# A spectral layer's forward transform: four buffers for the fp16 parts and a looser order between the engines

**Profiler page.** How to read it: one execution, slowest core, us unless ns; L and a number is a source line. 1 busy time by engine, 2 the same in 40 slices (tenths; PEclk the granted TensorE clock), 3 DMA queues, 4 the chain that set the end, 5 groups by cost and what they waited for, 6 DMA issues and landing times. The chain is left out here.

```text
span 4847.5 us, 126300 instructions
## 1 busy us (share of the span) xinstructions
PE 4411.3 (91%) x43186; PEld 2810.0 (58%) x43186; DVE 3693.8 (76%) x5717; ACT 2549.6 (53%) x4890; POOL 1718.5 (35%) x1963
## 2 busy tenths in 40 slices
PE   4999999999999999999999999995777667899999
PEld 2555555555555554555555545554666567788887
DVE  5777877778777787787877777777888798665555
ACT  2666656566666565666666556664777300233333
POOL 4455454554545545455454554543000000000000
PEclk9999999999999999999999999997999887899999
DMA  5867667676676766766767667678888899799999
GB/s 141 198 150 181 167 150 190 147 184 167 151 183 168 169 169 149 180 169 165 181 152 186 156 157 186 151 186 257 312 302 312 206 183 185 278 408 408 411 411 393
DMA packets 730988, 1042.28 MB, mean 215 GB/s; under 512 B 149184, under 2 KB 612832, under 8 KB 680928
## 3 DMA queue, kind: packets, MB, share of 16 engines
q1 hardware_dynamic: 658064, 1011.11, 74.9%
q10 hardware_dynamic: 72784, 29.63, 2.5%
HBM read 746.67 MB, written 293.88 MB: 215 GB/s over the span
## 5 line engine op out<-in xcount | busy, mean ns | idle before, releaser
L350 PE MATMUL bank<-ring_B,w_now 128*64 128x512 f16 (+1 forms) x14283 | 3100.7, 378 | 86.9 <-DVE ring_B L292 61.2
L350 PE MATMUL bank<-ring_A,w_now 128*64 128x512 f16 (+1 forms) x14283 | 3100.7, 378 | 0.0
L350 PEld LDWEIGHTS bank<-ring_B,w_now 128*64 128x64 f16 x14283 | 1551.9, 110 | 1530.1 <-issue 81.6
L350 PEld LDWEIGHTS bank<-ring_A,w_now 128*64 128x64 f16 x14283 | 1551.8, 110 | 3.5
L288 ACT COPY ring_B<-ring_A 64x516 f32<-64x516 f32 x1059 | 657.8, 621 | 943.0 <-DVE ring_A L574 912.1
L574 DVE SCALAR_TENSOR_TENSOR ring_A<-bank,ring_A 128x512 f16<-128x512 f32 (+1 forms) x1027 | 700.6, 682 | 468.0 <-ACT ring_A L418 448.6
L418 ACT ACTIVATE ring_A<-bank 128x512 f16<-128x512 f32 (+1 forms) x1027 | 601.9, 586 | 278.7 <-PE bank L350 276.9
L728 POOL TENSOR_TENSOR ring_A<-xn,ring_A 128x512 f16<-128x512 f32 x515 | 586.1, 1138 | 94.6 <-POOL xn L726 93.0
L1421 DVE SCALAR_TENSOR_TENSOR i_ot<-i_ob,i_bias_bc,i_xt 128x512 f32<-128x512 f32 x512 | 365.7, 748 | 281.5 <-DMA i_xt<-x 170.2
L1365 PE MATMUL i_ob<-i_back,i_u 128*128 128x256 f32 x2048 | 528.0, 380 | 5.0 <-DVE i_ot L1421 5.0
L290 ACT COPY ring_B<-ring_A 64x516 f32<-64x516 f32 x705 | 438.4, 622 | 8.1
(11 more groups left out here) (161 smaller groups left out, 5068.9 us busy)
## 6 DMA issues: line engine op xcount, KB each, us to landing
f_xt<-x SPq DMA_DIRECT2D x128, 1024.0 KB, 6.8
i_xt<-x SPq DMA_DIRECT2D x128, 1024.0 KB, 16.0
out<-i_ot SPq DMA_DIRECT2D x128, 1024.0 KB, 14.2
st_in_A<-in_x SPq DMA_DIRECT2D x65, 1024.0 KB, 7.3
st_in_B<-in_x SPq DMA_DIRECT2D x65, 1024.0 KB, 7.8
x_in_A<-in_x SPq DMA_DIRECT2D x324, 192.0 KB, 3.9
res_A<-in_x SPq DMA_DIRECT2D x324, 192.0 KB, 5.2
res_B<-in_x SPq DMA_DIRECT2D x324, 192.0 KB, 5.0
```

The source lines that it names most:

```text
L350: last = nc.tensor.matmul(dst[64 * half:64 * half + 64, 0:nb * IMG], w_now[n][:, w, 64 * dx:64 * dx + 64], r[side][:, kind, s0:s0 + nb, dx ...
```

**Old kernel.**

| | us |
|---|---|
| median of 3 runs | 4859.74 (4851.97 to 4865.74) |
| the profiled execution's own time | 4849.25 |
| its span, first to last instruction | 4847.5 |
| busy over the span: TensorE, VectorE, ScalarE, GpSimd | 4411.3, 3693.8, 2549.6, 1718.5 |
| granted TensorE clock, mean over the span | 0.966 |

**Reference program.**

```python
x = x + _L0_conv_ref(_gn(x), ...)
# layer 1: v = _gn(x)
X  = dht2d(v)                      # fft2, real minus imaginary part
Xr = flip_periodic(X)
Xc, Xrc = X[..., 96:160, 96:160], Xr[..., 96:160, 96:160]
total = einsum('bixy,ioxy->boxy', (Xc + Xrc) * 0.5, weight) \
      + einsum('bixy,ioxy->boxy', (Xc - Xrc) * 0.5, flip_periodic(weight))
x = x + dht2d(pad(total), is_inverse=True) + bias
```

**Patch.**

`xh` and `xl` get four buffers instead of two, `scale_now` two instead of one, and one semaphore per kind of event takes the place of one per buffer. ScalarE works three groups ahead (`hi(g + 3)`, then `take_f(g - 1)`), VectorE two (`lo(g + 2)`, then `take_y(g)`), and TensorE runs `over_w` one group behind `over_h`. The scale of the next sample is taken at group 2, and ScalarE waits for it at group 5. The sample loops of VectorE and ScalarE hold two samples, so that the scale's buffer is a constant, and the last two samples stand behind them written out. TensorE's last sample is written out as well. SyncE's loads wait for the same `lo` as before, counted on one semaphore. ScalarE's wait for two x tiles ahead of the weights' DMAs is gone. The instructions and their shapes are the same. The core of the diff:

```diff
-        scale_now = sb("scale_now", [P, C])
+        scale_now = [sb(f"scale_now{i}", [P, C]) for i in range(2)]
...
-        xh = [sb(f"xh{i}", [P, 4, 2 * IMG], f16) for i in range(2)]
-        xl = [sb(f"xl{i}", [P, 4, 2 * IMG], f16) for i in range(2)]
+        xh = [sb(f"xh{i}", [P, 4, 2 * IMG], f16) for i in range(NX)]
+        xl = [sb(f"xl{i}", [P, 4, 2 * IMG], f16) for i in range(NX)]
...
# SyncE
-                sp.wait_ge(lo_ready[g % 2], 2 * (g // 2 - 1))
+                sp.wait_ge(lo_ready, 2 * (g - NX) + 2)
                 load(0, g)
...
# TensorE
-            with pe.Fori(0, S) as s:
-                with pe.Fori(0, 4) as i:
-                    n = pe.snap(s * 4 + i)
-                    over_h(0, n)
-                    over_h(1, n)
-                    over_w(0, n)
-                    over_w(1, n)
...
+            def two(n, g, ahead=True):
+                over_h(g + 1, n + 1)
+                over_w(g, n)
+                if ahead:
+                    over_h(g + 2, n + 2)
+                over_w(g + 1, n + 1)
+
+            over_h(0, 0)
+            with pe.Fori(0, S - 1) as s:
+                with pe.Fori(0, 2) as i:
+                    n = pe.snap(s * 8 + i * 4)
+                    two(n, 0)
+                    two(pe.snap(n + 2), 2)
+                middle(s)
+            n = (S - 1) * 8
+            for g in (0, 2, 4, 6):
+                two(n + g, g, g < 6)
+            middle(S - 1)
...
# VectorE
-            def sample(s, last):
-                for p in range(4):
-                    n = dve.snap(s * 4 + p) if not isinstance(s, int) else s * 4 + p
-                    ahead = not (last and p == 3)
-                    nx, gx = n + 1, 2 * ((p + 1) % 4)
-                    take_y(2 * p, n, s)
-                    if ahead:
-                        lo(gx, 0, nx)
-                    take_y(2 * p + 1, n, s)
-                    if ahead:
-                        lo(gx, 1, nx)
-                        lo(gx + 1, 0, nx)
-                        lo(gx + 1, 1, nx)
-                    if p == 2 and not last:
-                        for buf in range(2):
-                            dve.wait_ge(lo_ready[buf], s * 8 + 8)
-                        take_scale(dve.snap(s + 1))
+            def sample(s, even, last):
+                snap = (lambda v: v) if isinstance(s, int) else dve.snap
+                n0 = snap(s * 8)
+                for g in range(8):
+                    if g == 2 and not last:
+                        take_scale(snap(s + 1), 1 - even)
+                    if g < 6 or not last:
+                        for j in range(2):
+                            lo((g + 2) % 8, j, n0 + (g + 2), even if g < 6 else 1 - even)
+                    take_y(g, n0 + g, s)
...
# ScalarE
                 act.wait_ge(x_here[g % NX], use * 16)
-                act.wait_ge(y_ps[g % 2], n + 1)
+                act.wait_ge(y_ps, n + 1)
...
-                for p in range(4):
-                    n = snap(s * 4 + p)
-                    if not (last and p == 3):
-                        if p == 3:
-                            act.wait_ge(now_ready, s + 2)
-                        for buf in range(2):
-                            g = 2 * ((p + 1) % 4) + buf
-                            hi(g, n + 1, s * 2 + ((p + 1) // 2 + 1))
-                    for buf in range(2):
-                        take_f(2 * p + buf, n, s)
-                    if p % 2:
-                        store(p // 2, n, s)
+                n0 = snap(s * 8)
+                for g in range(9):
+                    if g == 5 and not last:
+                        act.wait_ge(now_ready, s + 2)
+                    if g < 5 or g < 8 and not last:
+                        hi((g + 3) % 8, n0 + (g + 3), s * 2 + ((g + 3) // 4 + 1), even if g < 5 else 1 - even)
+                    if g:
+                        take_f(g - 1, n0 + (g - 1), s)
+                    if g in (4, 8):
+                        store(g // 4 - 1, n0 + (g - 1), s)
...
-            for g in range(2):
-                act.wait_ge(x_here[g], 16)
             load_weights(act, w, 0, wt, w_here)
             load_opposite(act, w, 0, wr, w_here)
             act.wait_ge(norm_ready, 1)
             act.wait_ge(now_ready, 1)
-            for g in range(2):
-                hi(g, 0, 1)
-            with act.Fori(0, S - 1) as s:
-                sample(s, False)
-            sample(S - 1, True)
+            for g in range(3):
+                hi(g, g, 1, 0)
+            with act.Fori(0, S // 2 - 1) as pair:
+                for even in range(2):
+                    sample(act.snap(pair * 2 + even), even, False)
+            sample(S - 2, 0, False)
+            sample(S - 1, 1, True)
```

More of the change, by code:

```diff
@@ L892, in build_forward @@
         x_here = [sem(f"x_here{i}") for i in range(NX)]
[L893 to L898, removed]
+        hi_ready, lo_ready, y_ps, y_ready, f_ps, f_ready = (
+            sem(n) for n in ("hi_ready", "lo_ready", "y_ps", "y_ready", "f_ps", "f_ready"))
         f_out = [sem(f"f_out{i}") for i in range(2)]
@@ L949, in over_h, with over_w @@
                             cols = slice(a * IMG + wc * P, a * IMG + (wc + 1) * P)
[L950 to L957, removed]
+                            nc.tensor.matmul(dst, xh[xb][:, c, cols], wave[:, 0, a], start=(a == 0), stop=False)
+                            nc.tensor.matmul(dst, xh[xb][:, c, cols], wave[:, 1, a], start=False, stop=False)
+                            last = nc.tensor.matmul(dst, xl[xb][:, c, cols], wave[:, 0, a], start=False, stop=(a == 1))
+                last.then_inc(y_ps, 1)
+            def over_w(g, n):
+                buf = g % 2
+                pe.wait_ge(y_ready, n + 3)
+                pe.wait_ge(f_ready, n + 1)
                 for k in range(4):
@@ L961, in over_w, with middle @@
                                             part_w(cs, wc), start=(k == 0), stop=(k == 3))
-                last.then_inc(f_ps[buf], 1)
+                last.then_inc(f_ps, 1)
             pe.wait_ge(norm_ready, 1)
-            with pe.Fori(0, S) as s:
-                with pe.Fori(0, 4) as i:
-                    n = pe.snap(s * 4 + i)
-                    over_h(0, n)
-                    over_h(1, n)
-                    over_w(0, n)
-                    over_w(1, n)
+            def middle(s):
                 pe.wait_ge(mid_ready, s + 1)
@@ L1105, in hi @@
                     ch = 4 * g + 2 * j
-                    nc.scalar.activation(part(xh[g % 2]), part(xt[g % NX]), ACT.Copy, scale=scale_now[:, ch:ch + 1]
-                                         ).then_inc(hi_ready[g % 2], 1)
+                    nc.scalar.activation(part(xh[g % NX]), part(xt[g % NX]), ACT.Copy, scale=scale_now[even][:, ch:ch + 1]
+                                         ).then_inc(hi_ready, 1)
             def take_f(g, n, s):
@@ L1118, in take_f, with sample @@
                 nc.scalar.activation(fs[half][:, 1, k, 0:M], made[:, 0, M:0:-1], ACT.Copy, scale=rs(0))
-                nc.scalar.activation(fs[half][:, 1, k, M:P], made[:, 1, M:0:-1], ACT.Copy, scale=rs(1)).then_inc(f_ready[buf], 1)
+                nc.scalar.activation(fs[half][:, 1, k, M:P], made[:, 1, M:0:-1], ACT.Copy, scale=rs(1)).then_inc(f_ready, 1)
             def store(half, n, s):
-                for buf in range(2):
-                    act.wait_ge(f_ready[buf], n + 2)
+                act.wait_ge(f_ready, n + 3)
                 for m in range(2):
                     act.dma_start(fv[s, :, m, 4 * half:4 * half + 4, :], fs[half][:, m]).then_inc(f_out[half], 16)
-            def sample(s, last):
+            def sample(s, even, last):
                 snap = (lambda v: v) if isinstance(s, int) else act.snap
```

49 lines of the change are left out of this document (26 added, 23 removed).

**Outcome.** The edit saved 0.83% of the run time.

| | before | after |
|---|---|---|
| median of 5 runs, us | 4859.74 (4847.57 to 4865.74) | **4817.52** (4814.38 to 4828.10) |
| ratio | | **0.9917** [0.9901, 0.9933], that is 33 to 48 us less |
| the profiled execution's own time, its span | 4849.25, 4847.5 | 4815.04, 4813.2 |
| granted clock, mean | 0.966 | 0.969 |

Ratios and intervals leave out one disturbed execution, of the kernel with four buffers alone (6775.7 us at a granted clock of 0.634). I account for the 34.

A forecast was written before the change was run, and what follows sets the result against it. Bound: a ring of four engines, with VectorE the busiest and waiting mostly at the sample boundary. Terms -13.6 - 8 - 3 = -24.6 us, from the median 4859.74, gave 4835 us; range 4816 to 4866.

The forecast's parts named there:

- What bounds it: Stage is a ring of four engines; VectorE has most work and waits mostly at the sample boundary, 2.33 us.
- Clean turn, -13.6: A sample's turn at full clock falls from 29.51 to 28.6 us, boundary stall 3.1; times 15, -13.6 us.
- The disturbed turns: Turns lengthened by slow TensorE patches or store issues: 0.95 us of patch cost falls to 0.4; times 15, -8 us.
- About 0.4 us: What a slow TensorE patch still costs VectorE per turn, through `take_f` and the next `hi`; one patch every turn.
- The 0.35 kept for a long store issue: ScalarE's slow issue of the middle row's store on the boundary path: 0.35 us a turn, the same before and after.
- The start: At the stage's start ScalarE issues weights without waiting for two x tiles: -3 us, ends -4.7 and +2.
- The first sample at nothing: GpSimd's weight copies, which slow VectorE, only move within the stage: no change.
- The boundary takes it back: Rival: slow patches also reach `over_w` of group 7, adding 1.1 us at the sample boundary; 4845 to 4860 us, chance 0.25.
- Loads too late: Rival: x loads take beyond the 8.4 us allowed, so `hi` waits; 4874 us and more, chance 0.08.
- TensorE stays slow: Rival: many short gaps hold TensorE at 1.2 GHz for half the stage; +30 us, 4890, chance 0.05.
- the signs that I named: Turns 29 to 29.6 us; `lo` waits once a sample, 3 us; `hi` never for TensorE; first `hi` near 3315 to 3317.
- the bandwidth rule weighed in the prediction: Skill's bound of about 358 GB/s HBM traffic per core: a turn's 9.4 MB need 26.3 us; given little weight.

The follow-up runs named there:

- `hi` first: Changed kernel with ScalarE making the next sample's `hi(3)` before the last `take_f`, the stores and the middle row: 4797.61 us, ratio 0.9878.
- filling the gap: Changed kernel with 96 small matmuls into an unused bank in TensorE's idle gap behind the sample boundary: 4818.51 us.

**Why the prediction was right, and where it was off.**

- **What bounds it: right.** The boundary was named, it stayed the one place where VectorE waits, and it bounds the changed kernel (`hi` first: -17 us).
- **Clean turn, -13.6: right.** Forecast 28.6 with a stall of 3.1; measured 28.3 to 28.9, mean 28.51 over 12 turns, stall 3.08. `take_f(7)` came at T + 1.26 (forecast T + 1.25). Against 29.51 that is 0.9 to 1.0 a turn, 14 to 15 us.
- **"The disturbed turns", -8: this term was mis-sized.** A patch in nearly every turn was right (11 of 12). "About 0.4 us" for it was not: filling the gap gives back at most 0.13. What a patch cost before, 0.95 in my working, was 0.7 to 1.0 by experiment. The mean turn fell by 2.06, not 1.46; over the 15 turns behind the first sample the stage gained 31.1 instead of 21.6. The 0.35 kept for a long store issue was also high: in the changed kernel's 14 turns there was one, 0.17 us a turn. A turn kept 0.1 to 0.2 us of disturbance where 0.75 was forecast, and that is nearly all of the miss. The reason for the step's error: I let a patch reach VectorE through `take_f` and the next `hi`. With four buffers `hi` hardly waits for a late `over_h`, and with the lag TensorE has work of the next group done before VectorE asks. The runs show the steps: a patch costs 0.7 to 1.0 us on the mean of all turns with two buffers, about 0.6 in a turn that has one with four in the old order, some 2.5 in such a turn with four in the new order without the lag, and next to nothing with both.
- **"The start", -3: wrong.** -0.3, less than two profiles of one kernel differ. The delay that I allowed for, 1 to 2 us, was 3.2 for the scale, and it came by the statistics, not the constants (0.6); the issue, which I let take the old 15.8 us, stretched to 26.3, and with it went the gain. That an issue can stretch with the transfers under way was not in the sum.
- **The first sample at nothing: wrong, by -3.0.** I had put GpSimd's copies of the weights at nothing since they "only move within the stage". While they run, in the first sample, several `lo` take 2.4 to 2.9 us instead of 1.28: 9.4 us more in all in the profile before (7.7 in the second one), 6.6 in the changed kernel. That difference is about the size of the 3.0. No run leaves the copies out, so it is a reading of the rows, and part is scatter: the same piece is 0.8 us shorter in the second profile of the kernel before.
- **Sum:** -24.6 forecast, -34.4 measured in the profiles: -9.5 from the turns, -3.0 from the first sample, +2.7 from the start. That the time still lies inside the range is partly luck: its lower end stood for the full start gain, which did not come.
- **Rivals.** *The boundary takes it back*: the stall grew by 0.75 as forecast, but the patches did not reach group 7. *Loads too late*: landing of 4.7 to 9.1 us, 6.0 at the median, against the 8.4 allowed (8.6 by my own times, T + 12.4 to T + 21); `hi` waited for a load 8 times in the stage. It becomes true only when the turn is 26 us. *TensorE stays slow*: 0.89 to 1.00 in all turns. Of the signs that I named, `lo` waiting once a sample for some 3 us came; three did not: turns took 28.3 to 28.9 and not 29 to 29.6, the first `hi` was hardly earlier, and `hi` still waits for TensorE, 14.4 us in all, which hold nobody up (`lo` waits for `hi` at the boundary alone).
- On the bandwidth rule weighed in the prediction: the stage with stores on SyncE moves 362 GB/s with the DMA engines full, near the 358 that the Trainium skill gives there, and the inverse transform moves 411. The Trainium skill's "HBM Reference" (Specifications (TRN2)) has the 358 as a core's share when both cores of a pair stream, and a core alone well above it, as 411 bears out. Why full engines move less here than there stays open.

**Open.** Why the profiled run of the kernel before lay 10.5 us below its median; why the other stages scatter by some 10 us between profiles; why the issue of the same 16 KB middle store takes 0.34 us mostly and 2.73 once.

**What to carry to other kernels.**

Take the engine with the most work, find the one place where it waits in each round, and price that wait and the disturbances that reach it apart: another buffer and a step of lag remove the second even where they leave the first, but the looser order without its buffers lost 58 us, while the buffers without the order won 24. Count the issue of stores and weights as work of the engine that issues them, and give it to an idle queue when that engine is on the path: here `hi` first and the stores on SyncE won as much again as the whole change (from 0.9917 to 0.9834; 39.6 us of the stage against 34.4). After that the DMA engines are full, and what is moved ahead of a load delays the load.

**What the hardware showed beyond expectation.**

- **Issuing a DMA can take microseconds.** The weights' DMAs held ScalarE's queue for 9.72, 9.62 and 5.45 us when issued beside 4 MB of x loads, and for 4.39, 4.92 and 4.64 when issued 11 us into the stage; however early they began, the last ended when the second weights' DMA landed, to 0.15 us. ScalarE computed nothing meanwhile.
- **A small load can be held up by large ones of another engine's queue.** 16 KB of statistics landed 6.7 us after their issue instead of 3.4 when ScalarE issued the weights at the same time, and the whole start hung on them.
- **More work on TensorE made the program faster** in the kernel before (1024 more matmuls, 12.2 us less of the stage), with the clock kept at 2.4 GHz; in the changed kernel 1440 more did nothing for it.
- **The busy share of the DMA engines does not give the rate.** It was 1.02 at 362 GB/s with the stores on SyncE and 1.00 at 279 GB/s in the first 27 us of the stage before.
